# Token lists of a mixture of experts: one-hot products on GpSimd, a quarter of the place one-hots on ScalarE, swapped operands

## The chip, the cores and the metric

The kernel runs on one core of a Trainium2 chip. The metric is device time in microseconds (us) for one launch, the median of several runs; lower is better. One execution was also taken by the hardware profiler; its records are the profile and the trace that this document quotes. Engines are called TensorE (PE, its weight loads PEld), VectorE (DVE), ScalarE (ACT), GpSimd (POOL) and SyncE (SP).

## The reference

One layer over 2 x 2048 tokens of width 512: a state-space mixer with a residual, then a mixture of 12 experts with a residual. Only the second half matters here:

```
probs = softmax(layernorm(x) @ gate_w.T)          # 4096 tokens, 12 experts
rw, sel = top_k(probs, 2);  rw = rw / rw.sum(-1)
cap = ceil(4096 / 12 * 1.25)                      # 427
for each expert e:
    mask = sel.T == e                             # first choices of all tokens, then second choices
    pos  = cumsum(mask.ravel()) - 1               # place of each choice in the expert's list
    tok  = the tokens whose pos < cap, in order
    h    = silu((x[tok] @ w1.T) * (x[tok] @ w3.T)) @ w2.T
    out[tok] += h * rw of the choice
```

So every expert gets a list of at most 427 tokens, in the order of the 8192 choices; later choices are dropped.

## The kernel before

The program has two blocks. `mixer` computes the state-space half in 16 blocks of 256 tokens, the gate's logits and the two choices of each token; it ends at 949.4 us of the profiled execution. `experts` (line 1318 on) makes the token lists and runs the 12 experts. All order inside a block is written out by hand with semaphores, one instruction stream per engine.

The lists. Choices lie as 128 partitions x 64 tiles (`N2`: 32 tiles of first choices, 32 of second). `HOT` [128, 64, 12] is the one-hot of the chosen expert (L1639), `INC` its running sums along the tiles (L1642, twelve scans). Two pairs of fp32r matrix products with a triangle of minus ones and a matrix of ones give the ranks (L1491, L1492); `RK` picks the chosen expert's (L1657), `POS` [128, 64] is the place of each choice in its expert's list (L1658). An expert's list has 4 pieces (`CT`) of 128 places, 512 in all (`CAPP`), of which 427 are used. Eight small chained instructions (L1660 to L1670) turn place and expert into `GF`, the number of the piece among 48 (`NG`, 12 experts x 4), and `PF`, the place within it, with everything past the capacity put out of range.

Then the lists are a sum of 64 outer products over the tiles. For each part of 8 tiles (`PART`) VectorE makes `OHG`, the one-hot of the piece (L1674, 8 x 48), and `OHP`, the one-hot of the place (L1677, 8 x 128). ScalarE multiplies the piece one-hots of the first 7 parts by the token's number, one tile per instruction with the number as the scale (L1563, 56 instructions, output `VALS`); VectorE does the last part in one instruction (L1680). TensorE adds up, one tile per product (L1498): weights `OHP` [128 x 128], streamed `VALS` [128 x 48], into one PSUM bank [128 places x 48 pieces]. VectorE turns the sums into two index tables, `take_from` and `add_to` (L1684 to L1687), and copies each expert's columns out (`pick`, L1693 to L1695).

```
mm = nc.tensor.matmul(bank[2][:, 0:NG], OHP[:, k, :], VALS[:, k, :], start=k == 0, stop=k == N2 - 1)
```

The experts. GpSimd waits for the first indices and for two small stores, and then issues all indirect DMAs: gathers of an expert's rows from HBM (`gather`, L1440 and L1445) and additions of its results into the output (`add`, L1453). Per expert TensorE transposes the gathered rows (L1510), multiplies by the two up projections (L1522) and the down projection (L1542, L1543); ScalarE and VectorE split operands into high and low parts and scale the results. ScalarE casts the first expert's weights (L1569, L1579) and loads the table for SiLU (L1615) behind its list work; SyncE loads weights two experts ahead, and VectorE's picks release what follows. GpSimd has no other work in this block, and its queue takes `gather`, `add` and the waits for landed additions strictly in the written order.

Of the kernel before, what the change touches and what calls it, by code (L numbers as in the profile page):

```python
# [53 lines left out]
L_ID = 0  # L54
L_ONE = L_ID + P
L_NEG = L_ONE + P
L_COL = L_NEG + P
L_REV = L_COL + P
L_GRP = L_REV + EXPERTS
L_TOK = L_GRP + EXPERTS * CT  # L60
L_SPARE = L_TOK + TOPK * NT
L_ALL = L_SPARE + EXPERTS * CT

# [4 lines left out]
def constants():  # L68
    c = np.zeros((P, C_LIST + L_ALL), np.float32)
    k, m = np.arange(P)[:, None], np.arange(P)[None, :]  # L70
    c[:, C_ID:C_ID + P] = k == m
    c[:, C_UP:C_UP + P] = k <= m
    c[:, C_LOW:C_LOW + P] = k > m
    for j in range(4):
        for half in range(2):
            for row in (0, LO):
                c[row + 2 * j + half, C_PACK + j * P + 64 * half:C_PACK + j * P + 64 * half + 64] = 1.0
    for h in range(2 * HEADS):
        c[h, C_SEL + h % HEADS] = 1.0
    t = c[:, C_LIST:]  # L80
    t[:, L_ID:L_ID + P] = k == m
    t[:, L_ONE:L_ONE + P] = 1.0
    t[:, L_NEG:L_NEG + P] = -(k >= m).astype(np.float32)
    t[:, L_COL:L_COL + P] = m
    t[:, L_REV:L_REV + EXPERTS] = EXPERTS - np.arange(EXPERTS)
    t[:, L_GRP:L_GRP + EXPERTS * CT] = np.arange(EXPERTS * CT)
    t[:, L_TOK:L_TOK + TOPK * NT] = k + P * (np.arange(TOPK * NT) % NT)[None, :] - TOK
    t[:, L_SPARE:L_SPARE + EXPERTS * CT] = k + P * (np.arange(EXPERTS * CT) % CT)[None, :]
    return c
# [1229 lines left out]
def experts(nc, tab, w13, w2, xn_d, out_d, SH, TOP, REV):  # L1319
# [5 lines left out]

    N2, NG = TOPK * NT, EXPERTS * CT
    PART = 8
    BY_ACT = 7
    HELD = 4
    SPLIT = (0,), range(1, DC)  # L1330
    UPPER = P // 2
# [2 lines left out]
    with ctx:  # L1334
        def sb(name, shape, dt=F32):
            return ctx.enter_context(nc.sbuf_tensor(name, shape, dt))

        def sem(name):
            return ctx.enter_context(nc.semaphore(name))

        bank = [ctx.enter_context(nc.psum_tensor(f"ebank{k}", [P, 512], F32)) for k in range(8)]
# [3 lines left out]
        HOT, INC = sb("HOT", [P, N2, EXPERTS], F32R), sb("INC", [P, N2, EXPERTS], F32R)  # L1345
        RK = sb("RK", [P, N2, EXPERTS])
        SUM, RC = sb("SUM", [P, BATCH, Q]), sb("RC", [P, BATCH, Q])
        POS, VAL, RF, RG = sb("POS", [P, N2]), sb("VAL", [P, N2]), sb("RF", [P, N2]), sb("RG", [P, N2])
        PL, PI, GI = sb("PL", [P, N2], U32), sb("PI", [P, N2], U32), sb("GI", [P, N2], U32)
        PF, GF = sb("PF", [P, N2]), sb("GF", [P, N2])  # L1350
        OHP, OHG = sb("OHP", [P, N2, P], F32R), sb("OHG", [P, N2, NG])
# [22 lines left out]
        H3, HP, HT = (sb(x, [FF, ROWS]) for x in ("H3", "HP", "HT"))  # L1374
        HS = [sb(f"HS{b}", [P, ROWS], F32R) for b in range(2)]

        chain, a_mat, v_oh, v_inc, p_rank, v_hot, v_grp, a_val, v_val, p_slots, v_list, v_side, d_side, v_ws = (
            sem(x) for x in "chain a_mat v_oh v_inc p_rank v_hot v_grp a_val v_val p_slots v_list v_side d_side v_ws".split())
# [30 lines left out]
        @block.sync  # L1409
        def _(sp):  # L1410
            def weights(e, r, m):
                b = r % 2
                at(sp, v_w13, e - 1)
                sp.dma_start(W13[b][:, :, :], w13[bass.ds(e, 1), :, :].rearrange("o (c p) f -> p (o c) f", p=P)).then_inc(d_wt[r], 16)
                at(sp, v_w2, e - 1)
                for k in range(2):
                    sp.dma_start(W2[b][k * FF:(k + 1) * FF, :], w2[bass.ds(e, 1), :, :].rearrange("o f d -> (o f) d")).then_inc(d_wt[r], 16)

            weights(0, 0, 0)
            weights(1, 1, 0)  # L1420
            sp.wait_ge(v_side, 1)
            for s in range(BATCH):
                t = slice((s + 1) * (NT // BATCH) - Q, (s + 1) * (NT // BATCH))
                sp.dma_start(side_of(xn_d, t), SH[:, t, :]).then_inc(d_side, 16)
            for e in range(2, HELD):
                weights(e, e, 0)
            with sp.Fori(1, EXPERTS // HELD) as i:
                for r in range(HELD):
                    weights(i * HELD + r, r, i)

        @block.gpsimd
        def _(pool):
# [50 lines left out]
        def _(pe):  # L1483
# [9 lines left out]
                                 ).then_inc(p_rank, 1)  # L1493
            for k in range(N2):
                if k % PART == 0:
                    pe.wait_ge(v_hot, k // PART + 1)
                    pe.wait_ge(a_val, k + PART) if k < BY_ACT * PART else pe.wait_ge(v_val, k // PART + 1 - BY_ACT)
                mm = nc.tensor.matmul(bank[2][:, 0:NG], OHP[:, k, :], VALS[:, k, :], start=k == 0, stop=k == N2 - 1)  # L1498
            mm.then_inc(p_slots, 1)

            def turn(e, r, m):

# [53 lines left out]
        def _(act):  # L1556
            nc.scalar.copy(ONER[:, :], tab[:, L_ONE:L_ONE + P]).then_inc(a_mat, 1)
            nc.scalar.copy(NEGR[:, :], tab[:, L_NEG:L_NEG + P]).then_inc(a_mat, 1)

            for k in range(BY_ACT * PART):  # L1560
                if k % PART == 0:
                    act.wait_ge(v_grp, k // PART + 1)
                nc.scalar.mul(VALS[:, k, :], OHG[:, k, :], tab[:, L_TOK + k:L_TOK + k + 1]).then_inc(a_val, 1)  # L1563

            def layers_high(e, r, m):
                b = r % 2
# [60 lines left out]
        def _(dve):  # L1627
            done = [0]

            def link(op):  # L1630

                done[0] += 1
                op.then_inc(chain, 1)
                dve.wait_ge(chain, done[0])
# [19 lines left out]
            for k in range(2):  # L1654
# [2 lines left out]
                link(nc.vector.tensor_tensor(RK[:, t, :], bank[k][:, 0:half * EXPERTS].rearrange("p (t e) -> p t e", e=EXPERTS), hot[:, t, :], ALU.mult))  # L1657
            link(nc.vector.tensor_reduce(POS[:, :], RK[:, :, :], AX.X, ALU.add))  # L1658

            link(nc.vector.tensor_scalar(VAL[:, :], POS[:, :], float(CAP), None, ALU.is_lt))  # L1660
            link(nc.vector.scalar_tensor_tensor(RF[:, :].rearrange("p (k t) -> p k t", k=TOPK), REV[:, :, :], -float(CAPP),
                                                POS[:, :].rearrange("p (k t) -> p k t", k=TOPK), ALU.mult, ALU.add))
            link(nc.vector.tensor_tensor(RG[:, :], RF[:, :], VAL[:, :], ALU.mult))
            link(nc.vector.tensor_scalar(PL[:, :], RG[:, :], float(EXPERTS * CAPP), None, ALU.add))

            nc.vector.tensor_scalar(GI[:, :], PL[:, :], P.bit_length() - 1, None, ALU.logical_shift_right)
            link(nc.vector.tensor_scalar(PI[:, :], PL[:, :], P - 1, None, ALU.bitwise_and))
            nc.vector.tensor_copy(GF[:, :], GI[:, :]).then_inc(v_list, 1)
            dve.wait_ge(v_list, 1)
            nc.vector.tensor_copy(PF[:, :], PI[:, :]).then_inc(v_list, 1)  # L1670
            pieces = tab[:, L_GRP:L_GRP + NG].rearrange("p (o g) -> p o g", o=1).to_broadcast([P, PART, NG])
            places = tab[:, L_COL:L_COL + P].rearrange("p (o g) -> p o g", o=1).to_broadcast([P, PART, P])
            for k in range(N2 // PART):
                nc.vector.tensor_tensor(OHG[:, part(k), :], pieces, each(GF[:, part(k)], NG), ALU.is_equal).then_inc(v_grp, 1)  # L1674
                if k == 0:
                    dve.wait_ge(v_list, 2)
                nc.vector.tensor_tensor(OHP[:, part(k), :], places, each(PF[:, part(k)], P), ALU.is_equal).then_inc(v_hot, 1)  # L1677
                if k >= BY_ACT:
                    dve.wait_ge(v_grp, k + 1)
                    nc.vector.tensor_tensor(VALS[:, part(k), :], OHG[:, part(k), :], each(tab[:, L_TOK:L_TOK + N2][:, part(k)], NG), ALU.mult).then_inc(v_val, 1)  # L1680

            dve.wait_ge(p_slots, 1)
            found = bank[2][:, 0:NG]
            link(nc.vector.scalar_tensor_tensor(empty[:, :], found, 0.0, tab[:, L_SPARE:L_SPARE + NG], ALU.is_equal, ALU.mult))  # L1684
            link(nc.vector.scalar_tensor_tensor(place_to[:, :], found, float(TOK), empty[:, :], ALU.add, ALU.add))
            nc.vector.tensor_copy(add_to[:, :], place_to[:, :]).then_inc(v_list, 1)
            link(nc.vector.tensor_scalar(take_from[:, :], place_to[:, :], float(TOK - 1), None, ALU.min))  # L1687
            dve.wait_ge(v_list, 3)

            def pick(e, r):  # L1690
                at(dve, p_turn, (e - HELD + 1) * DC)
# [118 lines left out]
```

## Time and profile before

| what | us |
|---|---|
| median of 3 runs (lowest to highest) | 1152.52 (1151.71 to 1152.76) |
| the profiled execution | 1155.42 |
| its span, first to last instruction | 1153.3 |
| TensorE busy | 1012.8 (88%) |
| VectorE busy | 869.6 (75%) |
| ScalarE busy | 657.5 (57%) |
| GpSimd busy | 361.3 (31%) |

How to read it. Times in rows are us from the start of the span unless marked ns. The shares are means over stages that are bound by different things: the mixer fills the first 950 us, the lists the next 26 us, the experts the rest. The granted clock is the part of TensorE's full clock that the throttle allowed; 0.50 is 1.2 GHz, 1.00 is 2.4 GHz. A timeline row merges equal instructions that follow each other: start, length of all, engine, line, operation, output<-inputs, shape, count, and in brackets the idle time before them with what ended it. Instructions of one engine overlap a little, so the spacing of starts can be less than a duration.

### The profile page before, as it was taken

Reading aid. Unit: us, or ns where it says so; the run is one execution under the profiler, and the core shown is the slowest. Engines: PE = TensorE matmul, PEld = TensorE weight load, DVE = VectorE, ACT = ScalarE, POOL = GpSimd, SP = SyncE. Lnnn points to the kernel's source line nnn. Section 1 sums busy time; section 2 is a strip of 40 time slices with the busy share of each in tenths; the row PEclk is TensorE's granted clock in tenths of the full one; section 3 lists DMA queues with packets and bytes.
Section 4 is the critical chain, followed back from the end, with each engine's and each line's share of the span. In section 5 each row is a group of like instructions: output and inputs, shape, how many; then the busy total and the mean of one; then the engine's idle time right before and its main releaser. Section 6 shows DMA issues by size and latency. Waiting matters only on the chain. (4 is left out here: it accounts for less than half of the span.)

```text
span 1153.3 us, 20871 instructions
## 1 busy us (share of the span) xinstructions
PE 1012.8 (88%) x7476; PEld 912.2 (79%) x7476; DVE 869.6 (75%) x2218; ACT 657.5 (57%) x1605; POOL 361.3 (31%) x274
## 2 busy tenths in 40 slices
PE   5689999999999999999999999999999745777830
PEld 5679999998999999989999999999998635555620
DVE  6777978797979797979797878878786767575530
ACT  5747575666666656666665756575755315564520
POOL 1131313131313131322313131413133210688854
PEclk9889999999999999999999999999999865797775
DMA  8010101010111111110102020201010221799874
GB/s 261 23 37 9 67 19 56 19 56 19 56 38 38 37 38 38 38 51 24 58 19 74 2 73 2 74 15 60 1 56 1 92 53 45 206 206 182 173 92 62
DMA packets 47268, 71.24 MB, mean 62 GB/s; under 512 B 12144, under 2 KB 19056, under 8 KB 47152
## 3 DMA queue, kind: packets, MB, share of 16 engines
q1 hardware_dynamic: 37856, 48.42, 13.0%
q0 software_dynamic: 9312, 21.52, 10.1%
q8 instruction: 58, 0.95, 0.3%
q14 instruction: 42, 0.34, 0.1%
HBM read 42.47 MB, written 28.51 MB: 62 GB/s over the span
## 5 line engine op out<-in xcount | busy, mean ns | idle before, releaser
L401 PE MATMUL bank<-uL,WH 128*128 128x256 f32 x1088 | 319.1, 293 | 10.3 <-ACT XC L726 9.5
L401 PE MATMUL bank<-uH,WL 128*128 128x256 f32 x1088 | 307.9, 283 | 0.0
L401 PE MATMUL bank<-uH,WH 128*128 128x256 f32 x1088 | 307.4, 283 | 0.0
L401 PEld LDWEIGHTS bank<-uL,WH 128*128 128x128 f32 x1088 | 206.9, 190 | 20.4 <-issue 7.9
L1050 DVE SCALAR_TENSOR_TENSOR XC<-RAW,CW,XC 128x256 f32<-128x256 f32 x384 | 217.4, 632 | 0.0
L401 PEld LDWEIGHTS bank<-uH,WL 128*128 128x128 f32 x1088 | 207.1, 190 | 2.0
L401 PEld LDWEIGHTS bank<-uH,WH 128*128 128x128 f32 x1088 | 206.5, 190 | 0.0
L718 ACT COPY RAW<-bank 128x256 f32<-128x256 f32 x144 | 54.4, 378 | 145.7 <-DVE XC L1050 94.4
L373 POOL TENSOR_TENSOR XC<-XC 128x512 f32<-128x512 f32 x48 | 62.2, 1297 | 216.6 <-ACT XC L780 214.3
L593 PE MATMUL bank<-OL,GH 128*128 128x512 f32 x256 | 104.1, 407 | 0.0
L593 PE MATMUL bank<-OH,GH 128*128 128x512 f32 x256 | 101.2, 395 | 0.0
L593 PE MATMUL bank<-OH,GL 128*128 128x512 f32 x256 | 101.1, 395 | 0.0
L357 POOL TENSOR_TENSOR M<-M,CBM 128x512 f32<-128x512 f32 x64 | 83.7, 1330 | 52.4 <-ACT M L752 52.4
L347 POOL TENSOR_TENSOR AH<-A1H,TAB 128x1024 fp32r<-128x1024 f32 x15 | 29.3, 1954 | 207.1 <-PE bank L521 207.1
L744 ACT ACTIVATE SZ<-bank 128x256 f32<-128x256 f32 x128 | 48.1, 376 | 73.3 <-PE bank L401 72.5
L1453 POOL DMA_INDIRECT out<-YS,TO x48 | 76.8, 1599 | 29.3 <-issue 17.8
L1171 DVE TENSOR_TENSOR GL<-XC,GH 128x512 fp32r<-128x512 f32 x64 | 44.1, 689 | 53.5 <-ACT GH L776 53.5
L726 ACT ACTIVATE XC<-bank,CB_,CW 128x256 f32<-128x256 f32 x128 | 74.3, 581 | 0.0
L364 POOL COPY S<-SN 128x512 f32<-128x512 f32 x16 | 13.4, 836 | 184.1 <-PE bank L568 184.1
L1161 DVE SCALAR_TENSOR_TENSOR XC<-XC,DSK,bank 128x256 f32<-128x256 f32 x128 | 55.4, 474 | 16.3 <-PE bank L568 16.3
L559 PE MATMUL bank<-M,XD 128*128 128x128 f32 x512 | 62.5, 275 | 3.1 <-POOL M L357 2.0
L559 PEld LDWEIGHTS bank<-M,XD 128*128 128x128 f32 x512 | 59.9, 192 | 3.5 <-POOL M L357 2.3
(233 smaller groups left out, 2233.4 us busy)
## 6 DMA issues: line engine op xcount, KB each, us to landing
U<-u SPq DMA_DIRECT2D x16, 512.0 KB, 3.7
X<-u SPq DMA_DIRECT2D x16, 512.0 KB, 3.7
out<-X SPq DMA_DIRECT2D x16, 512.0 KB, 2.8
normed<-XN SPq DMA_DIRECT2D x16, 512.0 KB, 2.8
W<-w SPq DMA_DIRECT2D x12, 256.0 KB, 3.5
W<-w SPq DMA_DIRECT2D x24, 128.0 KB, 4.5
XC<-w_in SPq DMA_DIRECT2D x2, 512.0 KB, 6.4
XD<-w_in SPq DMA_DIRECT2D x2, 512.0 KB, 8.1
```

Source lines behind the costliest of these rows:

```text
L357: pool.tensor_tensor(part, part, CBM[:, s // 2, :].rearrange("p (o l) -> p o l", o=1).to_broadcast([P, 4, P]), ALU.mult).then_inc(g_m, 1)
L373: pool.tensor_tensor(XC[b][:, two(0), :], XC[b][:, two(0), :], XC[b][:, two(g), :], ALU.add).then_inc(g_part, 1)
L401: mm = nc.tensor.matmul(out, w[:, c, wcols], x[:, c, ucols], start=k == 0, stop=k == 3 * DC - 1)
L559: nc.tensor.matmul(HB[s][:, k * BT + q * P:k * BT + (q + 1) * P], XD[:, q, h * P:(h + 1) * P], M[:, q, h, :], start=k == 0 and q == 0, sto ...
L593: mm = nc.tensor.matmul(LB[q][:, :], x[g % 2][:, k, t], w[:, h, :], start=g == 0 and k == 0 and i == 0, stop=g == 3 and k == 1 and i == 2)
L718: nc.scalar.copy(RAW[:, ring(c), 3:3 + BT], src).then_inc(a_raw, 1)
L726: nc.scalar.activation(dst, src, ACT.Identity, bias=CB_[:, c:c + 1], scale=CW[:, c, 3:4]).then_inc(a_piece, 1)
L744: nc.scalar.activation(SZ[:, GATE[k], :], IP[(NX + k + 1) % 2][:, 0:BT], ACT.Silu).then_inc(a_piece, 1)
L1050: op = nc.vector.scalar_tensor_tensor(dst, RAW[:, ring(c), k:k + BT], CW[:, c, k:k + 1], dst, ALU.mult, ALU.add)
L1161: op = nc.vector.scalar_tensor_tensor(XC[b][:, h, :], XC[b][:, h, :], DSK[:, h:h + 1], HB[g][:, k * BT:(k + 1) * BT], ALU.mult, ALU.add)
L1171: nc.vector.tensor_tensor(GL[g % 2][:, :, :], XC[b][:, two(g), :], GH[g % 2][:, :, :].bitcast(F32), ALU.subtract).then_inc(v_gl, 1)
L1453: pool.indirect_dma_start(out_d, bass.IndirectOffsetOnAxis(ap=TO[r][0:WIDTH[q], q:q + 1], axis=0), YS[r][0:WIDTH[q], q, :], None, compute_ ...
```

## The change

The piece one-hot over 48 is not made any more. The token's number is multiplied into the one-hot of the expert once (`NUMBERS`, VectorE, while TensorE makes the ranks), the one-hot of the piece within an expert has 4 columns (`PIECE`, one VectorE instruction), and GpSimd multiplies the two into `VALS` in four instructions, 16 tiles each. The order of the 48 columns becomes piece, expert. Places past the capacity are cut later by a mask, so four small instructions go from the chain ahead. Parts 3 and 7 of the place one-hots are made by ScalarE as Relu(1 - |column - place|) (`DIST`); VectorE makes the other six and reads the place numbers from a copy in PSUM that ScalarE puts there. The product loads `VALS` (48 columns) as weights and streams `OHP` (128 columns), so its result is [48 pieces x 128 places]; VectorE masks it into `FOUND`, and one more TensorE instruction transposes it back.

```diff
-L_GRP = L_REV + EXPERTS
-L_TOK = L_GRP + EXPERTS * CT
+L_MASK = L_REV + EXPERTS
+L_TOK = L_MASK + P
...
-    t[:, L_GRP:L_GRP + EXPERTS * CT] = np.arange(EXPERTS * CT)
+    t[:, L_MASK:L_MASK + P] = P * (k // EXPERTS) + m < CAP
...
-    BY_ACT = 7
+    BY_ACT, BY_DVE = (3, 7), (0, 1, 2, 4, 5, 6)
...
         @block.gpsimd
         def _(pool):
+            pool.wait_ge(v_piece, 1)
+            for k in range(0, N2, 2 * PART):
+                t = slice(k, k + 2 * PART)
+                pool.tensor_tensor(VALS[:, t, :].rearrange("p t (q e) -> p t q e", q=CT),
+                                   PIECE[:, t, :].rearrange("p t (q o) -> p t q o", o=1).to_broadcast([P, 2 * PART, CT, EXPERTS]),
+                                   NUMBERS[:, t, :].rearrange("p t (o e) -> p t o e", o=1).to_broadcast([P, 2 * PART, CT, EXPERTS]),
+                                   ALU.mult).then_inc(g_vals, 1)
...
             for k in range(N2):
                 if k % PART == 0:
-                    pe.wait_ge(v_hot, k // PART + 1)
-                    pe.wait_ge(a_val, k + PART) if k < BY_ACT * PART else pe.wait_ge(v_val, k // PART + 1 - BY_ACT)
-                mm = nc.tensor.matmul(bank[2][:, 0:NG], OHP[:, k, :], VALS[:, k, :], start=k == 0, stop=k == N2 - 1)
-            mm.then_inc(p_slots, 1)
+                    j = k // PART
+                    pe.wait_ge(a_hot, BY_ACT.index(j) + 1) if j in BY_ACT else pe.wait_ge(v_hot, BY_DVE.index(j) + 1)
+                    pe.wait_ge(g_vals, j // 2 + 1)
+                mm = nc.tensor.matmul(bank[2][0:NG, 0:P], VALS[:, k, :], OHP[:, k, :], start=k == 0, stop=k == N2 - 1)
+            mm.then_inc(p_found, 1)
+            pe.wait_ge(v_found, 1)
+            nc.tensor.transpose(bank[6][:, 0:NG], FOUND[:, :], tab[0:NG, L_ID:L_ID + NG]).then_inc(p_slots, 1)
...
-            for k in range(BY_ACT * PART):
-                if k % PART == 0:
-                    act.wait_ge(v_grp, k // PART + 1)
-                nc.scalar.mul(VALS[:, k, :], OHG[:, k, :], tab[:, L_TOK + k:L_TOK + k + 1]).then_inc(a_val, 1)
+            nc.scalar.copy(bank[5][:, 0:P], tab[:, L_COL:L_COL + P]).then_inc(a_places, 1)
+            act.wait_ge(v_places, 2)
+            for i, j in enumerate(BY_ACT):
+                for k in range(PART):
+                    place = PF[:, j * PART + k:j * PART + k + 1]
+                    op = nc.scalar.activation(DIST[i][:, k, :], tab[:, L_COL:L_COL + P], ACT.Abs, bias=place, scale=-1.0)
+                op.then_inc(a_dist, 1)
+                act.wait_ge(a_dist, i + 1)
+                nc.scalar.activation(OHP[:, part(j), :], DIST[i][:, :, :], ACT.Relu, bias=tab[:, L_ONE:L_ONE + 1], scale=-1.0).then_inc(a_hot, 1)
...
             op.then_inc(v_inc, 1)
+            link(nc.vector.tensor_tensor(NUMBERS[:, :, :], hot, each(tab[:, L_TOK:L_TOK + N2]), ALU.mult))
...
-            link(nc.vector.tensor_scalar(VAL[:, :], POS[:, :], float(CAP), None, ALU.is_lt))
...
-            for k in range(N2 // PART):
-                nc.vector.tensor_tensor(OHG[:, part(k), :], pieces, each(GF[:, part(k)], NG), ALU.is_equal).then_inc(v_grp, 1)
...
+            link(nc.vector.tensor_copy(PL[:, :], POS[:, :]))
+            nc.vector.tensor_scalar(PI[:, :], PL[:, :], P - 1, None, ALU.bitwise_and).then_inc(v_places, 1)
+            link(nc.vector.tensor_scalar(QI[:, :], PL[:, :], P.bit_length() - 1, None, ALU.logical_shift_right))
+            dve.wait_ge(v_places, 1)
+            nc.vector.tensor_copy(PF[:, :], PI[:, :]).then_inc(v_places, 1)
+            link(nc.vector.tensor_copy(QF[:, :], QI[:, :]))
+            pieces = tab[:, L_COL:L_COL + CT].rearrange("p (o q) -> p o q", o=1).to_broadcast([P, N2, CT])
+            nc.vector.tensor_tensor(PIECE[:, :, :], pieces, each(QF[:, :], CT), ALU.is_equal).then_inc(v_piece, 1)
+            dve.wait_ge(a_places, 1)
+            dve.wait_ge(v_places, 2)
+            places = bank[5][:, 0:P].rearrange("p (o g) -> p o g", o=1).to_broadcast([P, PART, P])
+            for k in BY_DVE:
                 nc.vector.tensor_tensor(OHP[:, part(k), :], places, each(PF[:, part(k)], P), ALU.is_equal).then_inc(v_hot, 1)
-                if k >= BY_ACT:
-                    dve.wait_ge(v_grp, k + 1)
-                    nc.vector.tensor_tensor(VALS[:, part(k), :], OHG[:, part(k), :], each(tab[:, L_TOK:L_TOK + N2][:, part(k)], NG), ALU.mult).then_inc(v_val, 1)
+            dve.wait_ge(p_found, 1)
+            nc.vector.tensor_tensor(FOUND[:, :], bank[2][0:NG, 0:P], tab[0:NG, L_MASK:L_MASK + P], ALU.mult).then_inc(v_found, 1)
...
             dve.wait_ge(p_slots, 1)
-            found = bank[2][:, 0:NG]
+            found = bank[6][:, 0:NG].rearrange("p (q e) -> p q e", e=EXPERTS)
...
```

## Rows read from the trace of the kernel before

**Rows 1.** Windows by stage: length, busy us (instructions) per engine, granted clock, DMA share, GB/s

```profile
100.00:900.00 800.00, 790.90 (x6235) 729.77 (x6234) 654.26 (x1695) 499.71 (x1249) 210.73 (x160) 1.00 0.11 38
...
1024.00:1153.30 129.30, 64.01 (x263) 45.47 (x261) 51.32 (x119) 42.78 (x80) 87.18 (x63) 0.72 0.77 137
...
975.50:986.40 10.90, 0.00 (x0) 0.00 (x0) 2.86 (x14) 0.00 (x0) 6.86 (x7) 0.50 0.61 172
949.90:975.50 25.60, 16.02 (x68) 15.31 (x68) 20.78 (x50) 15.52 (x61) 0.00 (x0) 0.50 0.16 42
```

The engines in each row are PE, PEld, DVE, ACT and POOL, in this order.

**Rows 2.** Chain that ended last, list stage: start, us, what

```profile
954.09 0.32 PE ebank L1492
...
959.02 1.92 ACT VALS L1563 x8
961.07 14.41 PE ebank L1498 x64
```

**Rows 3.** Timeline of VectorE in the list stage

```profile
953.20 0.14 DVE L1647 TENSOR_TENSOR SUM<-U 128x4 f32<-128x4 f32 x1
...
954.45 0.56 DVE L1657 TENSOR_TENSOR RK<-ebank,HOT 128x384 f32<-128x384 f32 x1 [0.59 <-PE ebank L1492]
955.16 0.56 DVE L1657 TENSOR_TENSOR RK<-ebank,HOT 128x384 f32<-128x384 f32 x1 [0.16 <-PE ebank L1492]
...
956.74 0.20 DVE L1660 TENSOR_SCALAR VAL<-POS 128x64 f32<-128x64 f32 x1
...
957.76 0.20 DVE L1666 TENSOR_SCALAR GI<-PL 128x64 uint32<-128x64 uint32 x1
957.87 0.19 DVE L1667 TENSOR_SCALAR PI<-PL 128x64 uint32<-128x64 uint32 x1
...
958.43 0.55 DVE L1674 TENSOR_TENSOR OHG<-U,GF 128x384 f32<-128x384 f32 x1
958.90 1.22 DVE L1677 TENSOR_TENSOR OHP<-U,PF 128x1024 fp32r<-128x1024 f32 x1
960.04 0.55 DVE L1674 TENSOR_TENSOR OHG<-U,GF 128x384 f32<-128x384 f32 x1
...
975.51 0.21 DVE L1684 SCALAR_TENSOR_TENSOR empty<-ebank,U 128x48 f32<-128x48 f32 x1 [3.69 <-PE ebank L1498]
```

**Rows 4.** Timeline of VectorE, beside GpSimd (first two) and without it

```profile
847.09 1.28 DVE L1116 TENSOR_TENSOR BD<-bank,ESUF 128x512 f32<-128x512 f32 x2
...
925.08 1.46 DVE L1106 TENSOR_TENSOR XC<-XC,REVS 128x336 f32<-128x336 f32 x1
...
929.27 0.51 DVE L1106 TENSOR_TENSOR XC<-XC,REVS 128x336 f32<-128x336 f32 x1
```

**Rows 5.** Timeline of GpSimd in the same stretches

```profile
846.99 1.95 POOL L347 TENSOR_TENSOR AH<-A1H,TAB 128x1024 fp32r<-128x1024 f32 x1 [11.93 <-PE bank L521]
...
923.39 2.78 POOL L373 TENSOR_TENSOR XC<-XC 128x512 f32<-128x512 f32 x2 [2.86 <-ACT XC L780]
```

**Rows 6.** GpSimd's groups by form: count, busy us, mean ns of one, idle before

```profile
L373 POOL TENSOR_TENSOR XC<-XC 128x512 f32<-128x512 f32 x48 | 62.2, 1297 | 216.6 <-ACT XC L780 214.3
...
L347 POOL TENSOR_TENSOR AL<-A1L,TAB 128x1024 fp32r<-128x1024 f32 x15 | 28.4, 1895 | 0.0
...
L387 POOL TENSOR_TENSOR WL<-XN,WH 128x1024 fp32r<-128x1024 f32 x1 | 2.6, 2555 | 0.0
```

**Rows 7.** Timeline of ScalarE in the mixer, eight with a per-partition scale

```profile
881.47 2.44 ACT L798 ACTIVATE AL<-TAB,A1L 128x128 fp32r<-128x128 f32 x8
```

**Rows 8.** ScalarE's groups by form, a cast over 1024

```profile
L785 ACT CAST WH<-SZ 128x1024 fp32r<-128x1024 f32 x2 | 2.1, 1058 | 0.0
```

**Rows 9.** Timeline of TensorE: mixer at full clock, experts at half clock

```profile
838.03 0.60 PE L505 MATMUL bank<-TAB,A 128*8 128x128 f32 x4
...
987.28 0.34 PE L1510 MATMUL ebank<-U,XL 48*128 48x48 f32 x1
```

**Rows 10.** One line's instructions: duration ns, shortest/median/longest

```profile
L505 PE MATMUL bank<-TAB,A x64: 272/273/421, 63.8 to 892.2; 128*8 128x128 f32 x64
```

More of the change, by code:

```diff
@@ L1347, in experts @@
         SUM, RC = sb("SUM", [P, BATCH, Q]), sb("RC", [P, BATCH, Q])
[L1348 to L1351, printed above, removed]
+        POS = sb("POS", [P, N2])
+        PL, PI, QI = sb("PL", [P, N2], U32), sb("PI", [P, N2], U32), sb("QI", [P, N2], U32)
+        PF, QF, PIECE = sb("PF", [P, N2]), sb("QF", [P, N2]), sb("PIECE", [P, N2, CT])
+        NUMBERS = sb("NUMBERS", [P, N2, EXPERTS])
+        OHP = sb("OHP", [P, N2, P], F32R)
+        DIST = [sb(f"DIST{k}", [P, PART, P]) for k in range(len(BY_ACT))]
         VALS = sb("VALS", [P, N2, NG], F32R)
+        FOUND = sb("FOUND", [NG, P])
         empty, place_to = (sb(x, [P, NG]) for x in ("empty", "place_to"))
@@ L1375, in experts @@
         HS = [sb(f"HS{b}", [P, ROWS], F32R) for b in range(2)]
-        chain, a_mat, v_oh, v_inc, p_rank, v_hot, v_grp, a_val, v_val, p_slots, v_list, v_side, d_side, v_ws = (
-            sem(x) for x in "chain a_mat v_oh v_inc p_rank v_hot v_grp a_val v_val p_slots v_list v_side d_side v_ws".split())
+        chain, a_mat, a_places, v_oh, v_inc, p_rank, v_places, v_piece, g_vals, v_hot, a_dist, a_hot = (
+            sem(x) for x in "chain a_mat a_places v_oh v_inc p_rank v_places v_piece g_vals v_hot a_dist a_hot".split())
+        p_found, v_found, p_slots, v_list, v_side, d_side, v_ws = (
+            sem(x) for x in "p_found v_found p_slots v_list v_side d_side v_ws".split())
         d_wt, d_xs, d_ys = ([sem(f"{x}{r}") for r in range(HELD)] for x in "d_wt d_xs d_ys".split())
@@ L1658, in _ @@
             link(nc.vector.tensor_reduce(POS[:, :], RK[:, :, :], AX.X, ALU.add))
-            link(nc.vector.tensor_scalar(VAL[:, :], POS[:, :], float(CAP), None, ALU.is_lt))
-            link(nc.vector.scalar_tensor_tensor(RF[:, :].rearrange("p (k t) -> p k t", k=TOPK), REV[:, :, :], -float(CAPP),
-                                                POS[:, :].rearrange("p (k t) -> p k t", k=TOPK), ALU.mult, ALU.add))
-            link(nc.vector.tensor_tensor(RG[:, :], RF[:, :], VAL[:, :], ALU.mult))
@@ L1664, in _ @@
[L1664 to L1671, printed above, removed]
@@ L1672, in _ @@
-            places = tab[:, L_COL:L_COL + P].rearrange("p (o g) -> p o g", o=1).to_broadcast([P, PART, P])
-            for k in range(N2 // PART):
-                nc.vector.tensor_tensor(OHG[:, part(k), :], pieces, each(GF[:, part(k)], NG), ALU.is_equal).then_inc(v_grp, 1)
-                if k == 0:
-                    dve.wait_ge(v_list, 2)
+            link(nc.vector.tensor_copy(PL[:, :], POS[:, :]))
+            nc.vector.tensor_scalar(PI[:, :], PL[:, :], P - 1, None, ALU.bitwise_and).then_inc(v_places, 1)
@@ L1682, in _, with by_expert @@
+            nc.vector.tensor_tensor(FOUND[:, :], bank[2][0:NG, 0:P], tab[0:NG, L_MASK:L_MASK + P], ALU.mult).then_inc(v_found, 1)
+            def by_expert(x):
+                return x.rearrange("p (e q) -> p e q", e=EXPERTS)
             dve.wait_ge(p_slots, 1)
-            found = bank[2][:, 0:NG]
-            link(nc.vector.scalar_tensor_tensor(empty[:, :], found, 0.0, tab[:, L_SPARE:L_SPARE + NG], ALU.is_equal, ALU.mult))
-            link(nc.vector.scalar_tensor_tensor(place_to[:, :], found, float(TOK), empty[:, :], ALU.add, ALU.add))
+            found = bank[6][:, 0:NG].rearrange("p (q e) -> p e q", e=EXPERTS)
@@ L1686, in _ @@
+            link(nc.vector.scalar_tensor_tensor(by_expert(empty[:, :]), found, 0.0, by_expert(tab[:, L_SPARE:L_SPARE + NG]), ALU.is_equal, ALU.mult))
+            link(nc.vector.scalar_tensor_tensor(by_expert(place_to[:, :]), found, float(TOK), by_expert(empty[:, :]), ALU.add, ALU.add))
             nc.vector.tensor_copy(add_to[:, :], place_to[:, :]).then_inc(v_list, 1)
             link(nc.vector.tensor_scalar(take_from[:, :], place_to[:, :], float(TOK - 1), None, ALU.min))
-            dve.wait_ge(v_list, 3)
+            dve.wait_ge(v_list, 1)
```

## The prediction

> **What bounds the kernel now.** I read the windows by stage first [rows 1]. Between the end of the first block (949.9) and the end of the program three stretches follow each other: 25.6 us in which the token lists are made, 10.9 us in which GpSimd issues the first gathers and nothing computes but 2.9 us of VectorE, and then the experts, at whose end GpSimd's queue of indirect DMAs is the busiest engine (87.2 of the last 129.3 us). The reader is to see that GpSimd has no instruction in the list stage, and that TensorE runs there at a granted clock of 0.50, against 1.00 in the long mixer stretch.
>
> The chain of waits [rows 2] says what the list stage consists of: after the ranks, ScalarE's first eight scaled copies, then 64 products one behind the other for 14.41 us. ScalarE and TensorE go in step there: eight copies take 1.92 us, eight products 14.41 / 8 = 1.80 us. VectorE makes a piece one-hot and a place one-hot per part of eight tiles, every 1.61 us (958.43 to 960.04) [rows 3], so it is third, close behind. A change here must speed up all three.
>
> **The change part by part.** All times below are in the profiled execution; what I compare at the end is the start of the first instruction behind the products, 975.51 [rows 3].
>
> *NUMBERS.* One new 128 x 768 product on VectorE between the scans and the sums. From 384 elements in 0.55 us and 1024 in 1.22 us [rows 3], an element costs 1.05 ns and an instruction 0.15 us besides, so 768 cost 0.95 us, and 0.03 us to the next chained instruction. Behind it lay 0.59 us of waiting for the ranks, and 0.16 us before the second half. The sums took 0.66 us, 953.20 to that wait; the first half of the ranks then starts at 953.20 + 0.98 + 0.66 = 954.84, the second at 955.43 for 955.16: 0.27 us on the path.
>
> *The short chain.* Before: eight small instructions from 956.74 to 958.43, 1.69 us. After: five, of 0.20 us each, chained ones 0.23 us apart, unchained ones 0.11 us [rows 3]: 0.23 + 0.11 + 0.22 + 0.11 + 0.23 = 0.90 us, then PIECE with 256 elements, 0.15 + 256 x 1.05 ns = 0.42 us. From 957.01 that puts the end of PIECE at 958.33, and the first place one-hot, which overlaps its end, at about 958.25.
>
> *VectorE.* Eight piece one-hots and one scaled product (9 x 0.55 us) go, and two of eight place one-hots. Six stay, 1.14 us apart: 958.25 + 5 x 1.14 + 1.22 = 965.17. Do they slow down beside a busy GpSimd? With two SBUF inputs, yes: one 128 x 336 product took 1.46 us beside GpSimd and 0.51 us without it [rows 4, 5]. With one input in PSUM, no: two of 512 elements at 847.09 took 1.28 us under GpSimd's product of 846.99 [rows 4, 5], where 0.15 + 512 x 1.05 ns gives 0.69 us for one. The change copies the place numbers into PSUM, so I take 1.22 us unchanged. The copy itself (some 0.3 us of a ScalarE that idles from 950.4 on) costs nothing, as its reader comes 8 us later; without that cover it would cost its 0.3 us.
>
> *GpSimd.* Four products of 128 x 768 with both inputs broadcast. Nearest row: 1024 elements, also broadcast and rounded to fp32r, 1.90 us [rows 6]. In proportion that is 1.42 us; by the unbroadcast row (512 in 1.30 us) 1.95 us; at worst the whole 2.56 us of an unbroadcast one over 1024, since runs of 12 elements may cost more than runs of 128. I take 1.6 us, close to the nearest row: from 958.40 the four are ready at 960.0, 961.6, 963.2 and 964.8. GpSimd's own queue loses nothing: the gathers behind these four wait for the end of the products anyway. Here the Trainium skill speaks against the change: "GPSIMD Engine Reference", Engine selection, puts elementwise products on VectorE because two inputs run about half as fast on GpSimd. An estimate by that page, twice VectorE's 0.95 us, is 1.9 us each; the last would be ready at 966.0 and the end 0.8 us later. The row of 1.90 us for 1024 against VectorE's 1.22 us shows a factor of 1.56 in this kernel.
>
> *ScalarE.* 56 scaled copies go. Parts 3 and 7 come instead: eight instructions with a per-partition operand on 128 x 128, of which eight took 2.44 us [rows 7], then one over 1024, 1.06 us by a cast of that size [rows 8]. From 957.87: part 3 at 961.4, part 7 at 964.85. Part 3 is wanted when VectorE's parts 0 to 2 are done (961.75), part 7 last. Were the two functions 1 us slower per part, part 7 would come at 966.9, within the spread below. The weight casts behind them on ScalarE move ahead of the gathers by the same 7 us and are not waited for.
>
> *TensorE.* The product now loads 48 columns as weights and streams 128, where it loaded 128 and streamed 48. At this clock an fp32r product with 128 streamed columns is not in the trace. Low end: in this same stage fp32r products of 384 columns follow each other every 0.32 us [rows 2], one column per cycle of 1.2 GHz; 128 columns by that are 0.107 us. High ends: plain f32 products with 128 columns and only eight weights take 0.11 us from one to the next at the full clock (four in 0.60 us [rows 9], of which the last one's own time is 0.27 us [rows 10]), two cycles per column; that is 0.213 us at the half clock, and each such product is recorded twice, so 0.427 us in all. I take 0.107 us, since its row is of the same type, stage and clock. The first pair of parts starts at 960.0, and VectorE's parts then set the pace (8 x 0.107 = 0.86 us against 1.14 us). The last two parts start when part 6 is there, 965.2; the last product starts 15 x 0.107 = 1.6 us later and takes some 0.34 us by a short one at this clock [rows 9]: 967.2.
>
> *Added behind it.* A masked copy of 128 columns on VectorE (0.15 + 128 x 1.05 ns = 0.28 us; with the wait 0.32 us) and one transpose of 48 rows (0.34 us [rows 9]; with its weights and the wake 0.55 us): 968.1. The strided reads of the transposed result stay 48 elements wide, so they cost as before.
>
> **Sum.** 975.5 - 968.1 = 7.4 us earlier. Everything behind it, the gathers first, hangs on this point and shifts as a whole; what is late next is the landing of the first gather, as now. The profiled execution took 1155.42 us (span 1153.3), 2.9 us above the median of the runs; I take the difference off the median: 1152.5 - 7.4 = 1145.1.
>
> Inner spread: if the clock rises while the products run, the last 16 cost half, 0.8 us more gain. GpSimd at 1.95 us makes it 966.2 before the last 16 products, 1.0 us less gain; at 2.56 us 968.6, 3.4 us less (1148.5). The higher clock among the experts coming some 2 us earlier or later against their work is worth about 1 us either way.
>
> **The rivals.** *Slower:* the swapped product runs at the whole f32 price, 0.427 us. The place is TensorE, from 960.0: 64 x 0.427 = 27.3 us, plus 0.3 and 0.9 us, ends at 988.5, 13.0 us late: 1165.5. It decides from 0.224 us a product on ((975.5 - 1.2 - 960.0) / 64). For it: the present product streams 48 columns in 0.225 us, 5.6 cycles per column, so nothing here shows few fp32r columns running fast. Against it: 384 columns cost one cycle each, and each of the 64 products is recorded once. *No change, by TensorE:* two cycles per column, 0.213 us: 13.7 us from 960.0, end 974.9, 1151.9. *No change, by GpSimd:* runs of 12 elements cost twice the unbroadcast row, 3.9 us each: 958.4 + 15.6 + 1.7 + 0.3 + 0.9 = 976.9, 1153.9; it breaks even at 3.5 us. For it: no product of GpSimd here has three levels of indices; against it: broadcasting over two levels made them cheaper, not dearer. *The shift is lost later* would need work among the experts that does not start from the lists; the only such work is the first weight loads, and the list stage has a DMA share of 0.16 [rows 1], so they are long there. I give it nothing of its own.
>
> **How the numbers follow.** Forecast 0.78; full f32 price 0.08; two cycles per column 0.06; slow GpSimd 0.08, of which a quarter still ends faster, half the same, a quarter slower. A measurement of this kernel tells 0.2%, 2.3 us, from no change. Faster 0.78 + 0.02 = 0.80; same 0.06 + 0.04 = 0.10; slower 0.08 + 0.02 = 0.10. The range holds the forecast with its inner spread: from 1143.2 (the clock twice in favour, 1.8 us, and 0.1 us) to 1149.0 (GpSimd at 2.56 us, and half a us of the rest).
>
> **What would show it.** In the changed profile: the 64 products some 7 us long in all, with gaps that end on VectorE's place one-hots; GpSimd's four at 1.4 to 2 us; VectorE's six still at 1.22 us beside them; the first gather issued 7 us earlier; the experts' stretch as long as before. It is wrong if the products stand 0.2 us or more apart, if TensorE's gaps end on GpSimd, or if the gathers start early and the end does not.

## The result and the profile after

The changed kernel takes 1142.68 us, median of 4 runs (1141.81 to 1144.8), beside 1152.64 us (1151.71 to 1154.86, 4 runs) for the kernel before: a ratio of 0.9915, interval 0.9902 to 0.9928. The forecast was 1145.1 us with a range from 1143.2 to 1149.0; the time lies 0.5 us below its lower end. The profiled execution of the changed kernel took 1144.8 us, span 1143.0 us.

First the windows by stage of the changed kernel (columns as in [rows 1]). The list stage is cut from VectorE's first HOT to the first instruction behind the products, then come the wait for the first gather and the experts.

```profile
949.85:966.90 17.05, 8.20 (x69) 7.44 (x69) 15.06 (x39) 9.79 (x24) 5.89 (x4) 0.55 0.23 63
966.90:977.63 10.73, 0.00 (x0) 0.00 (x0) 2.86 (x14) 0.24 (x1) 6.68 (x7) 0.58 0.60 172
977.63:1143.00 165.37, 100.76 (x432) 72.86 (x432) 82.22 (x194) 68.92 (x130) 109.44 (x84) 0.75 0.79 151
...
949.85:965.10 15.25, 6.81 (x53) 6.33 (x54) 14.78 (x38) 8.01 (x22) 5.89 (x4) 0.50 0.26 71
965.20:966.20 1.00, 1.00 (x17) 0.87 (x15) 0.00 (x0) 0.98 (x3) 0.00 (x0) 1.00 0.00 0
```

The list stage lasts 17.05 us; before, the same cut gives 25.59 us. The wait behind it is nearly as long as in [rows 1], 10.73 us for 10.9. The last two rows show something the forecast had only in its spread: the granted clock is 0.50 until 965.1 and 1.00 behind it, while the last products run.

VectorE's timeline in the list stage, beside [rows 3]:

```profile
953.13 0.94 DVE L1669 TENSOR_TENSOR NUMBERS<-HOT,U 128x768 f32<-128x768 f32 x1
...
957.76 0.42 DVE L1696 TENSOR_TENSOR PIECE<-U,QF 128x256 f32<-128x256 f32 x1
958.10 6.87 DVE L1701 TENSOR_TENSOR OHP<-ebank,PF 128x1024 fp32r<-128x1024 f32 x6
966.26 0.28 DVE L1704 TENSOR_TENSOR FOUND<-ebank,U 48x128 f32<-48x128 f32 x1 [1.29 <-PE ebank L1514]
966.90 0.21 DVE L1711 SCALAR_TENSOR_TENSOR empty<-ebank,U 128x48 f32<-128x48 f32 x1 [0.36 <-PE ebank L1517]
```

The six place one-hots take 6.87 us, so one still goes every 1.13 us. The last line is the instruction that stood at 975.51.

GpSimd's timeline from the lists to the first gather. Its four products start 1.46 us apart, take 1.50 us each, and all lie beside VectorE's six:

```profile
958.26 5.89 POOL L1444 TENSOR_TENSOR VALS<-PIECE,NUMBERS 128x768 fp32r<-128x768 f32 x4 [31.18 <-DVE PIECE L1696]
969.12 1.25 POOL L1455 DMA_INDIRECT XS<-normed,IX  x1 [4.97 <-issue]
```

TensorE's timeline from the products to the first expert:

```profile
959.91 6.32 PE L1514 MATMUL ebank<-OHP,VALS 128*48 128x128 f32 x64 [4.92 <-POOL VALS L1444]
966.60 0.26 PE L1517 MATMUL ebank<-U,FOUND 48*128 48x48 f32 x1 [0.38 <-DVE FOUND L1704]
977.63 0.90 PE L1528 MATMUL ebank<-U,XS 128*128 128x128 f32 x3 [10.77 <-DMA XL<-normed,IXL]
...
986.12 0.49 PE L1528 MATMUL ebank<-U,XS 128*128 128x128 f32 x3
```

64 products in 6.32 us, against 14.41 us in [rows 2], and in one group: TensorE does not run dry between them. By the trace they start 0.107 us apart until the clock rises. GpSimd is no bound: at that spacing TensorE needs 16 x 0.107 = 1.71 us for what GpSimd makes in 1.46 us. The last two lines are the first expert's first transposes and the next ones of the same size behind its first products, 8.5 us later; a run below compares this stretch.

ScalarE makes two parts, each by eight distances and one clamp over 1024 elements; these are the first part's lines:

```profile
957.66 2.45 ACT L1585 ACTIVATE DIST<-U,PF 128x128 f32<-128x128 f32 x8 [7.18 <-DVE PF L1692]
960.14 1.15 ACT L1588 ACTIVATE OHP<-DIST,U 128x1024 fp32r<-128x1024 f32 x1
```

### The profile page after: what moved, and what is told of

It reads as the page before. It is cut to its first block and busy times, and to the rows that moved or that the text cites. A ratio compares the mean times of both kernels' runs of the same rounds, so it can differ in the third digit from the quotient of the medians.

```text
span 1143.0 us, 20831 instructions
## 1 busy us (share of the span) xinstructions
PE 1004.7 (88%) x7477; PEld 904.2 (79%) x7477; DVE 864.2 (76%) x2207; ACT 651.4 (57%) x1568; POOL 363.5 (32%) x278
## 5 line engine op out<-in xcount | busy, mean ns | idle before, releaser
L1468 POOL DMA_INDIRECT out<-YS,TO x48 | 73.7, 1536 | 31.0 <-issue 16.7
```

What stands on the lines that cost most here:

```text
L1468: pool.indirect_dma_start(out_d, bass.IndirectOffsetOnAxis(ap=TO[r][0:WIDTH[q], q:q + 1], axis=0), YS[r][0:WIDTH[q], q, :], None, compute_ ...
```

## The experiments

Two questions were left. The first: is each part of the change worth what the forecast said. The second: the lists end 8.5 us earlier, but the medians lie 9.96 us apart. Theory A says that the earlier start of the experts falls better against the steps of the granted clock, so that they run faster too. Theory B says that this rest is a draw of the executions, which differ from each other by more than that.

All kernels in one table, worked out from the windows and the runs. "Lists" is the list stage, "experts" all that lies behind it, both in us of the one profiled execution; each ratio is against runs of the kernel before that were timed beside it.

| kernel | lists | experts | median (range, runs) | ratio [interval] |
|---|---|---|---|---|
| before | 25.59 | 177.78 | 1152.64 (1151.71–1154.86, 4) | |
| changed | 17.05 | 176.05 | 1142.68 (1141.81–1144.80, 4) | 0.9915 [0.9902, 0.9928] |
| changed again | 17.01 | 176.27 | 1144.73 (1142.54–1145.52, 5) | 0.9926 [0.9913, 0.9940] |
| operands back | 24.17 | 175.37 | 1149.83 (1148.21–1152.89, 7) | 0.9976 [0.9962, 0.9989] |
| VALS on VectorE | 21.58 | 177.07 | 1148.87 (1145.81–1150.31, 5) | 0.9954 [0.9937, 0.9970] |
| places in SBUF | 23.12 | 177.62 | 1151.72 (1148.77–1153.96, 10) | 0.9982 [0.9970, 0.9993] |
| all places on VectorE | 18.80 | 177.94 | 1145.96 (1145.36–1146.92, 4) | 0.9932 [0.9915, 0.9949] |
| short delay | 18.73 | 175.56 | 1146.03 (1144.75–1146.61, 6) | 0.9931 [0.9918, 0.9945] |
| long delay | 20.44 | 177.07 | 1147.39 (1146.56–1148.13, 6) | 0.9945 [0.9931, 0.9958] |
| changed, filled wait | 17.00 | 173.31 | 1141.83 (1141.21–1145.78, 6) | 0.9906 [0.9889, 0.9923] |
| before, filled wait | 25.60 | 173.29 | 1149.22 (1148.06–1152.53, 10) | 0.9974 [0.9961, 0.9988] |

**The changed kernel again**, unedited.

> The changed kernel once more, nothing edited. The lists end (start of the first instruction behind the products) at 966.9 in its first profile, 8.6 us earlier than before; the whole span is 10.3 us shorter, the medians differ by 10.0. Theory A (the rest, 1.4 to 1.7 us, belongs to the change: the experts start at another place against the steps of the clock, and always do): median again 1142 to 1143, and in the new profile the experts' stretch, from that instruction to the end, is again 176 us. Rival B (the experts' stretch varies from execution to execution and the first profiles were two draws): the list stage repeats to 0.1 us but the stretch may be anywhere from 175 to 178 us, and the median of more runs moves towards 1144.

Measured: 1144.73 us, 2 us above the first median, with the lists at 17.01 us. The median of the first four runs had been a low draw.

**The swap undone**: one-hots of places are the weights again, the mask is turned and the transpose is gone.

```diff
-mm = nc.tensor.matmul(bank[2][0:NG, 0:P], VALS[:, k, :], OHP[:, k, :], ...)
+mm = nc.tensor.matmul(bank[2][:, 0:NG], OHP[:, k, :], VALS[:, k, :], ...)
...
-pe.wait_ge(v_found, 1)
-nc.tensor.transpose(bank[6][:, 0:NG], FOUND[:, :], ...).then_inc(p_slots, 1)
...
-found = bank[6][:, 0:NG].rearrange("p (q e) -> p e q", e=EXPERTS)
+found = FOUND[:, :].rearrange("p (q e) -> p e q", e=EXPERTS)
```

> Only the swap is undone: weights 128 columns of place one-hots, 48 streamed columns, the mask applied to the result as it lies, no transpose. Theory (the weight load of 128 columns paces the product at 0.213 us at the half clock): 64 products take 13.7 us from 959.9, the clock stays at 0.50 as it did before, the lists end at about 974.2, so nearly all of the 8.6 us is gone: 1149.5 to 1151.5. Rival (ScalarE's 56 copies were the pace, and the work moved to GpSimd is what counts): the products take 8 us or less and the lists end before 969, within 2 us of the changed kernel.

Lists 24.17 us, 7.1 us longer than in the changed kernel, as expected. TensorE's timeline:

```profile
958.56 13.82 PE L1514 MATMUL ebank<-VALS,OHP 128*128 128x48 f32 x64 [4.93 <-POOL VALS L1444]
```

13.82 us for 64 products, the last of which takes 0.39 us: (13.82 - 0.39) / 63 = 0.213 us from one start to the next, again in one unbroken group. With the old operands TensorE alone sets the pace, and all that GpSimd and ScalarE save goes into waiting for it. The granted clock stays 0.50 throughout.

**GpSimd's products on VectorE**, each ahead of its pair of place one-hots.

```diff
-    pool.tensor_tensor(VALS[:, t, :]..., PIECE[:, t, :]..., NUMBERS[:, t, :]..., ALU.mult).then_inc(g_vals, 1)
...
-for k in BY_DVE:
+for k in range(N2 // PART):
+    if k % 2 == 0:
+        nc.vector.tensor_tensor(VALS[:, t, :]..., PIECE[:, t, :]..., NUMBERS[:, t, :]..., ALU.mult).then_inc(g_vals, 1)
+    if k in BY_DVE:
         nc.vector.tensor_tensor(OHP[:, part(k), :], places, ...).then_inc(v_hot, 1)
```

> Only GpSimd's four products move back to VectorE, interleaved with its six place one-hots. Theory (VectorE then paces the last parts): 4 x 0.87 us more on VectorE, its last one-hot ends at 968.4 instead of 965.0; the lists end 2.0 to 3.5 us later than in the changed kernel: 1144.5 to 1146. Rival (the products of TensorE are the only pace): the lists end less than 1 us later, 1142.5 to 1143.5.

Lists 21.58 us, 4.5 us longer, and a median of 1148.87 us, both more than expected. VectorE's timeline, the first product and the last one-hot:

```profile
957.70 0.96 DVE L1697 TENSOR_TENSOR VALS<-PIECE,NUMBERS 128x768 fp32r<-128x768 f32 x1
...
966.84 1.22 DVE L1702 TENSOR_TENSOR OHP<-ebank,PF 128x1024 fp32r<-128x1024 f32 x1
```

And TensorE's:

```profile
959.85 2.22 PE L1507 MATMUL ebank<-OHP,VALS 128*48 128x128 f32 x16 [5.49 <-DVE OHP L1702]
962.98 4.22 PE L1507 MATMUL ebank<-OHP,VALS 128*48 128x128 f32 x32 [0.91 <-DVE OHP L1702]
968.11 1.94 PE L1507 MATMUL ebank<-OHP,VALS 128*48 128x128 f32 x16 [0.91 <-DVE OHP L1702]
```

Now the gaps end on VectorE's one-hots, the last 16 products start only at 968.11, and they take 1.94 us instead of 1.15 us (965.08 to 966.23 in the changed kernel), as the granted clock stays 0.50 here. The four products cost VectorE 4 x 0.95 = 3.8 us; the half clock at the end adds most of the rest. By the row, one product is 1.58 times as long on GpSimd (1.50 us against 0.95 us). The Trainium skill, "GPSIMD Engine Reference", Engine selection, says about twice and puts such work on VectorE; the direction agrees, the factor is smaller here, and moving the work by that rule made this stage longer, because GpSimd has nothing else to do in it.

**The places read from SBUF** instead of the copy in PSUM.

```diff
-places = bank[5][:, 0:P].rearrange(...).to_broadcast([P, PART, P])
+places = tab[:, L_COL:L_COL + P].rearrange(...).to_broadcast([P, PART, P])
```

> Only the place numbers are read from SBUF instead of PSUM; the copy to PSUM stays, unread. Theory (two SBUF inputs on VectorE and a busy GpSimd exclude each other): VectorE's six one-hots and GpSimd's four products alternate, so that together they take up to 6 x 1.14 + 4 x 1.47 = 12.7 us in place of 6.9; the last one-hot ends at 968 to 971, the lists 2 to 5 us later: 1144.5 to 1148. Rival (the two engines do not disturb each other here): no difference beyond 0.3 us in the list stage.

Lists 23.12 us, 6.1 us longer, where 2 to 5 us were expected; the median, 1151.72 us, lies far over the 1148 us of the expectation. The timeline of VectorE and GpSimd:

```profile
956.72 12.12 DVE L1701 TENSOR_TENSOR OHP<-U,PF 128x1024 fp32r<-128x1024 f32 x6
956.88 9.74 POOL L1444 TENSOR_TENSOR VALS<-PIECE,NUMBERS 128x768 fp32r<-128x768 f32 x4 [31.20 <-DVE PIECE L1696]
```

Both engines lose: 12.12 us instead of 6.87 us for VectorE's six, 9.74 us instead of 5.89 us for GpSimd's four. While both have work, a one-hot and a product come every 2.44 us, close to the 1.13 + 1.46 = 2.59 us of the two one behind the other. The granted clock stays 0.50 here too. This is the part of the change that a reader of the diff would overlook: without the copy of 128 columns the whole change is worth 0.18%. The Trainium skill, "SBUF — State Buffer", Who interferes with whom, gives the rule: GpSimd shares one pair of SBUF ports with VectorE, and the lock on it is exclusive. The two rows agree, and so do the one-hots of the changed kernel, which have one input in PSUM and take 1.22 us beside GpSimd.

**All eight place one-hots on VectorE.**

```diff
-BY_ACT, BY_DVE = (3, 7), (0, 1, 2, 4, 5, 6)
+BY_ACT, BY_DVE = (), (0, 1, 2, 3, 4, 5, 6, 7)
...
-act.wait_ge(v_places, 2)
```

> Only ScalarE's two parts of place one-hots go back to VectorE, which makes all eight in order. Theory (VectorE paces the last parts): its last one-hot ends at 958.1 + 7 x 1.13 + 1.22 = 967.2 instead of 965.0; the last eight products follow at the higher clock, 0.06 us each, so the lists end 1.4 to 2.3 us later: 1143.8 to 1145.2. Rival (ScalarE's share is spare, TensorE has slack): less than 0.5 us later.

Lists 18.80 us, 1.75 us longer, as expected; the median is 0.8 us over the expected 1145.2 us. TensorE's timeline:

```profile
958.45 5.80 PE L1514 MATMUL ebank<-OHP,VALS 128*48 128x128 f32 x48 [4.92 <-POOL VALS L1444]
964.70 0.67 PE L1514 MATMUL ebank<-OHP,VALS 128*48 128x128 f32 x8 [0.45 <-DVE OHP L1700]
965.83 0.68 PE L1514 MATMUL ebank<-OHP,VALS 128*48 128x128 f32 x8 [0.46 <-DVE OHP L1700]
```

Here VectorE sets the pace of the last parts: the last two groups start 1.13 us apart, the spacing of its one-hots, and both gaps end on one. ScalarE's quarter is the smallest part of the change.

**Two delays** on VectorE between the products and the lists' first small instruction; they compute a minimum that nothing reads.

```diff
+for w in (1024, 256):            # the long one: (1024, 1024, 688)
+    idle = DIST[0][:, :, :].rearrange("p t l -> p (t l)")[:, 0:w]
+    link(nc.vector.tensor_tensor(idle, idle, DIST[1][:, :, :]..., ALU.min))
```

> The changed kernel with two idle VectorE instructions (128 x 1024 and 128 x 256, about 1.7 us) put behind the products, ahead of the index tables. Theory A (the place against the clock's steps decides): the experts' stretch, counted from the end of the delay, changes by 1 us or more, and the wait from the first transposes to the higher clock changes by the 1.7 us of the delay or its complement; the median is not 1.7 us above the changed kernel but off by 1 us or more. Rival B (run-to-run spread): median 1.7 us above the changed kernel, to 0.5 us.

> [...] Rival B: 3.4 us above it as well; the short delay tells the two apart, and this one is its control.

By theory A the short delay moves the end by something other than its own length; for the long one both theories say its length, 3.4 us, so it is the control. The lists end 1.7 and 3.4 us later. The medians are 1146.03 and 1147.39 us; over the median of all ten executions of the unedited changed kernel (1144.3 us) that is 1.8 and 3.1 us. A shift goes through to the end as a shift, to within the spread of the medians. The experts' stretch is 175.56 us with the short delay and 177.07 us with the long one; three profiles of one and the same kernel spread further (below), so these two values decide nothing.

**Three more profiles**, two of the kernel before and one of the changed one, unedited.

> The kernel before, unedited, one more profile. Nine profiles so far share the experts' code; their stretch from the first instruction behind the products to the end is 177.8 us in the one of before, and 175.4 to 177.9 us in the changed kernel and its variants. Theory B (the stretch is drawn anew in each execution): another value between 175 and 178 us, not 177.8 to 0.2 us; the list stage again 25.6 us to 0.1. Rival A (it belongs to the kernel before): 177.5 to 178.0 us again.

> The same kernel and the same expectation as the first look at it; the two together say how far the stretch varies. The mixer, up to the first instruction of the lists, is expected to vary too, between 947 and 950 us, with the time at which the granted clock first rises: in the profiles so far a first rise at 16.6 us goes with 947.5 us and one at 19.6 us with 949.9 us.

> The changed kernel, unedited, a third profile. Theory B: list stage 17.0 us to 0.1, experts' stretch anywhere from 175 to 178 us. Rival A: stretch 176.0 to 176.3 us, as in its first two.

Windows of the first of them, lists and experts:

```profile
948.80:974.39 25.59, 16.01 (x68) 15.31 (x68) 20.77 (x51) 15.50 (x61) 0.00 (x0) 0.50 0.16 42
974.39:1149.82 175.43, 99.51 (x432) 71.75 (x432) 84.68 (x208) 69.11 (x130) 118.47 (x90) 0.73 0.78 153
```

Of the second:

```profile
948.32:973.91 25.59, 16.02 (x68) 15.31 (x68) 20.78 (x50) 15.51 (x61) 0.00 (x0) 0.50 0.17 42
973.91:1150.52 176.61, 99.53 (x432) 71.68 (x432) 84.73 (x208) 69.10 (x130) 118.82 (x90) 0.74 0.77 152
```

Of the changed kernel:

```profile
950.14:967.20 17.06, 8.21 (x69) 7.44 (x69) 15.07 (x40) 9.80 (x24) 5.88 (x4) 0.55 0.24 63
967.20:1144.99 177.79, 101.30 (x432) 73.06 (x432) 84.62 (x208) 69.25 (x131) 117.22 (x90) 0.73 0.78 151
```

The list stage repeats to 0.05 us in every profile; the experts' stretch of the kernel before is 177.78, 175.43 and 176.61 us, that of the changed one 176.05, 176.27 and 177.79 us. The means are 176.6 and 176.7 us. Nothing is left of a gain among the experts, and theory B accounts for all that was measured. Three profiles each, 2.4 and 1.7 us wide, can't exclude a gain of 1 us, so theory A has no support but is not excluded at that size.

**The wait for the first gather filled**, in the changed kernel with 40 products that nothing reads, in the kernel before with 36 of the same, behind its last product.

```diff
+for k in range(40):
+    nc.tensor.matmul(bank[7][:, 0:512], NEGR[:, :], INC[:, :, :].rearrange("p t e -> p (t e)")[:, 0:512], start=True, stop=True)
```

> The changed kernel with 40 products of 128 x 512 into an unused PSUM bank, which TensorE does while it waits for the first gather; their results are not used. Theory (the half clock of the first experts is on the path: their transposes and products take 8.7 us from 977.6 to 986.3 at half clock): the clock stays at 1.00 through the wait, the first expert takes 4.5 us instead, and the experts' stretch is 2 to 4 us shorter: 1139 to 1141. Rival (GpSimd's queue and the landings set the experts' stretch): the first transposes are faster, but the stretch shrinks by less than 0.7 us.

> The kernel before with 36 products of 128 x 512 into an unused PSUM bank while TensorE waits for the first gather. Theory (the half clock of the first experts is on the path in both kernels, apart from the lists): the experts' stretch is some 3 us shorter, as it was in the changed kernel; median 2 to 3.5 us under the kernel before. Rival (it needs the shorter lists): less than 1 us.

TensorE's timeline of the changed kernel with its wait filled:

```profile
966.45 9.36 PE L1519 MATMUL ebank<-INC,NEGR 128*128 128x512 f32 x40
976.51 0.55 PE L1530 MATMUL ebank<-U,XS 128*128 128x128 f32 x3 [0.70 <-DMA XL<-normed,IXL]
...
981.63 0.49 PE L1530 MATMUL ebank<-U,XS 128*128 128x128 f32 x3
```

and its windows, the wait and all that lies behind the lists:

```profile
966.56:976.51 9.95, 9.25 (x41) 7.33 (x41) 2.86 (x14) 0.28 (x1) 6.01 (x6) 1.00 0.56 166
966.56:1139.87 173.31, 106.56 (x472) 77.84 (x472) 84.61 (x208) 69.30 (x131) 118.06 (x90) 0.79 0.79 155
```

The same window of the kernel before with its wait filled:

```profile
973.74:1147.03 173.29, 108.04 (x468) 78.66 (x468) 84.91 (x208) 68.83 (x130) 116.83 (x90) 0.77 0.80 155
```

In the changed kernel the granted clock stays 1.00 up to the first expert, whose first transposes and products run from 976.51 to 981.63, 5.1 us where 4.5 us was expected, against 8.5 us without the filling (977.63 to 986.12). The experts' stretch is 173.3 us in both kernels, 3.3 us under the mean of the unfilled profiles and 2.1 us under the lowest stretch of any other kernel in the table. For the kernel before that is a gain of its own: 1149.22 us beside 1152.7 us of the unedited kernel (ratio 0.9974, interval below 1). The changed kernel with its wait filled has the lowest median of all, 1141.83 us, though not the 1139 to 1141 us that was expected. It was not timed side by side with the unfilled changed kernel, and the two ranges overlap, so that it beats it rests on the experts' stretch of one profile.

## Why the prediction was right and where it failed

*The step that failed* is the end of the sum: "the last product starts 15 x 0.107 = 1.6 us later", then 0.34 us for that product and 0.9 us for the masked copy and the transpose. Up to there the forecast at the half clock came out near: the 64 products start at 959.91 (forecast 960.0), VectorE's last place one-hot ends at 964.97 (965.2). But the clock rises at 965.1, and the last 16 products stand 0.06 us apart, not 0.107 us: the last one starts 0.93 us behind the first of them, 0.7 us sooner than the sum has it. The forecast named this and left it in the spread. The tail from the end of the last product to the first small instruction took 0.67 us, for the 0.9 us taken. The list stage became 8.54 us shorter, not 7.4 us; these two terms and the 0.2 us by which the last one-hot came early make up 1.1 us of the 2.4 us between forecast and median.

*The other part* is the range. It was built on one profiled execution and the median of three runs. For the clock among the experts it had 1 us either way, but that stretch alone varies by 2.4 us in three profiles of one kernel, and the start of the list stage by over 2 us. Over all runs the kernel before has a median of 1153.4 us (47 runs, 1150.2 to 1156.0), the changed one 1144.3 us (10 runs, 1141.8 to 1146.9): 9.2 us apart, close to the 8.5 us of the lists. With the measured 8.5 us the sum gives 1152.5 - 8.5 = 1144.0 us, which lies in the range. The other 1.3 us of the first median look like luck, a low draw of four runs: the median of all ten speaks for that, but a small gain behind the lists is not excluded.

*The pacing* was told otherwise than it came: no gaps that end on VectorE. The forecast held 8 x 0.107 = 0.86 us per part of TensorE against 1.14 us of VectorE, but VectorE makes only six of the eight parts, 6 x 1.14 / 8 = 0.86 us per part: the two run level. TensorE goes at its own pace from 959.91 on and reaches part 6 at 965.08, 0.1 us behind VectorE's last one-hot. When the clock rises sooner, hardly anything is won: in the second profile of the changed kernel it rose 14.7 us behind the start of the list stage instead of 15.3 us, part 6 then waited for VectorE, and the stage was 0.05 us shorter.

*The products* at the low end of the bounds, 128 columns in 0.107 us, one column per cycle of 1.2 GHz: shown. The durations by form, of the weights and of the products:

```profile
L1514 PEld LDWEIGHTS ebank<-OHP,VALS x64: 120/197/202, 959.9 to 965.9; 128*48 128x48 f32 x64
L1514 PE MATMUL ebank<-OHP,VALS x64: 218/308/339, 959.9 to 966.0; 128*48 128x128 f32 x64
```

64 records for 64 products, the shortest ones at the higher clock. At the half clock their starts are 0.107 us apart, the low end of the forecast's bounds; the 16 behind a gap in the run with VALS on VectorE say nearly the same, (1.94 - 0.31) / 15 = 0.109 us. The rivals of two cycles per column and of the whole f32 price are excluded, and undoing the swap brings the 0.213 us per product back. The swap changes the weights and the streamed columns together, so no run tells which of the two made the old product slow.

*GpSimd* took 1.50 us per product, forecast 1.6 us, its proportional bound 1.42 us; the third index level cost at most the 0.08 us between, so this rival falls too. *VectorE* stayed at 1.22 us beside it, as argued from [rows 4, 5], and the run with the places in SBUF shows what the copy into PSUM saves. *ScalarE* took 2.45 and 1.15 us for the 2.44 and 1.06 us taken. *NUMBERS* took 0.94 us for 0.95 us. *Nothing given back later*: the first gather is issued at 969.12 instead of 977.72, its landing is what the experts still wait for, and their stretch is as long as before.

The parts don't add up. Undone one at a time, the swap is worth 7.1 us, the PSUM copy 6.1 us, GpSimd's products 4.5 us and ScalarE's quarter 1.75 us, together 19.5 us where all give 8.54 us: each one undone makes its engine the bound and wastes most of what the others save. In the first three the clock also stays 0.50 to the end of the lists.

## What to carry to other kernels

When three engines run nearly in step, price the change by the engine that becomes the bound once all parts are in, and expect undoing one part to lose most of the gain. Before work goes to GpSimd beside a VectorE product of two SBUF inputs, see whether one of them can be read from PSUM: here both engines paid without that, 6.1 us in all. Put the draw of the executions into the range: profiles of one unedited kernel differed by 2.4 us here in a stretch that no edit touched, and by 0.05 us in the list stage.

## What the runs showed of the hardware

- When the granted clock first reaches 1.00 differs from execution to execution, and the start of the list stage goes with it in 13 of the 14 profiles, among them 16.6 us and 947.5, 17.7 and 948.1, 18.5 and 948.8, 19.6 and 949.9, 19.9 and 950.1; the exception is 17.0 and 949.2. That is a draw of over 2 us ahead of any work that the change touches.
- In the changed kernel the clock rose while the lists' products ran one behind the other, at 965.1 in the first profile; with all places on VectorE it rose at 963.2. It stayed 0.50 to the end of the lists with VALS on VectorE and with the places in SBUF, where TensorE idled 0.9 and 1.35 us between groups, and also with the old operands, though those products ran 13.8 us without a gap. The runs do not tell why.
- Unused products in a wait for a DMA went with 3.3 us less behind the lists in both kernels, one profile each; the first expert then ran at a granted clock of 1.00.
- A place one-hot on VectorE with both inputs in SBUF is recorded at 2.52 us beside GpSimd and at 1.22 us with one input in PSUM.
